# Block barriers of a graph and mixture-of-experts kernel with and without the drain of GpSimd

**Profile.** How to read it: one execution, slowest core, us unless ns; L and a number is a source line. 1 busy time by engine, 2 the same in 40 slices (tenths; PEclk the granted TensorE clock), 3 DMA queues, 4 the chain that set the end, 5 groups by cost and what they waited for, 6 DMA issues and landing times. The chain is left out here.

```text
span 6940.0 us, 113554 instructions
## 1 busy us (share of the span) xinstructions
PE 4623.5 (67%) x23328; PEld 3590.1 (52%) x23329; DVE 3284.3 (47%) x10456; ACT 2960.7 (43%) x7576; POOL 2148.9 (31%) x2057
## 2 busy tenths in 40 slices
PE   2411111366565677777777479799999998369997
PEld 1300000233323555555555479677777776369997
DVE  6511111487666666666666745533334333522222
ACT  0200000266666555555555523256655665623332
POOL 2477777300002555555555222100000000422221
PEclk8655555698767888888888589899999999589999
DMA  4377676322224656665566456547753444556665
GB/s 131 113 212 199 193 202 194 116 89 95 95 93 131 165 164 166 169 168 167 163 167 166 127 162 181 146 145 223 221 177 93 133 134 117 165 155 181 181 181 168
DMA packets 623736, 1084.57 MB, mean 156 GB/s; under 512 B 74390, under 2 KB 502093, under 8 KB 616748
## 3 DMA queue, kind: packets, MB, share of 16 engines
q1 hardware_dynamic: 504252, 733.75, 35.3%
q0 software_dynamic: 112144, 268.88, 15.3%
q10 hardware_dynamic: 7200, 80.28, 2.8%
HBM read 782.21 MB, written 309.57 MB: 157 GB/s over the span
## 5 line engine op out<-in xcount | busy, mean ns | idle before, releaser
L740 POOL DMA_INDIRECT arena<-table,arena x1664 | 1667.0, 1002 | 1909.3 <-DVE arena L877 1481.3
L686 PE MATMUL banks<-arena 128*128 128x392 bf16 x2368 | 654.0, 432 | 1198.9 <-issue 846.0
L1416 PE MATMUL banks<-parts,a_wide 128*128 128x512 f32 x4900 | 1179.9, 399 | 17.9 <-ACT a_wide L1439 17.9
L940 PE MATMUL banks<-arena 128*128 128x261 f32 x3328 | 1157.6, 487 | 0.0
L686 PEld LDWEIGHTS banks<-arena 128*128 128x128 bf16 x2368 | 342.1, 151 | 1510.6 <-issue 1470.8
L1416 PEld LDWEIGHTS banks<-parts,a_wide 128*128 128x128 f32 x4900 | 918.3, 189 | 262.9 <-ACT a_wide L1439 47.2
L1439 ACT CAST a_wide<-arena 128x896 fp32r<-128x896 f16 x700 | 658.9, 942 | 421.8 <-PE banks L1416 407.0
L709 ACT CAST arena<-banks 128x1568 f16<-128x1568 f32 x200 | 293.1, 1465 | 1261.2 <-issue 716.9
L940 PEld LDWEIGHTS banks<-arena 128*128 128x128 f32 x3328 | 701.9, 234 | 87.1
L2344 ACT ACTIVATE rings<-banks,b_sb 128x128 f32<-128x128 f32 x1296 | 370.6, 369 | 827.8 <-PE banks L2377 827.7
L658 DVE TENSOR_TENSOR arena<-arena 128x1024 bf16<-128x1024 f16 x296 | 203.9, 689 | 1083.2 <-issue 597.6
(11 more groups left out here) (367 smaller groups left out, 5313.2 us busy)
## 6 DMA issues: line engine op xcount, KB each, us to landing
arena<-counts SPq DMA_DIRECT2D x700, 224.0 KB, 2.5
arena<-in_L_ffn_W SPq DMA_DIRECT2D x114, 1024.0 KB
edge_rows<-arena SPq DMA_DIRECT2D x364, 264.0 KB
arena<-edge_rows SPq DMA_DIRECT2D x364, 264.0 KB
counts<-arena ACTq DMA_DIRECT2D x50, 1568.0 KB
arena<-in_L_ffn_w SPq DMA_DIRECT2D x64, 1024.0 KB
arena<-near_rows SPq DMA_DIRECT2D x416, 128.0 KB
expert_in<-rings SPq DMA_DIRECT2D x25, 2028.0 KB
```

The source lines that it names most:

```text
L686: last = pe.matmul(psum_all[:, bass.ds(bank, KEYS)], oh_b[:, p // LB % (OR // LB), :, p % LB], oh_k[:, p // KB % (OR // KB), :, p % KB], s ...
L740: pool.indirect_dma_start(out=got[:, r, j, :], out_offset=None, in_=table0, in_offset=bass.IndirectOffsetOnAxis(ap=src_sb[:, 2 * pair + j: ...
L940: last = pe.matmul(banks_a[u][:, 0:mw], onehot[:, u % GS, j, :], msg[:, u % RB, j, 0:mw], start=False, stop=False, skip_group_check=True)
L1416: last = pe.matmul(psum[u][:, 0:2 * D], a_wide[:, at:at + P], parts[:, a * 2 * D:(a + 1) * 2 * D], start=(a == 0), stop=(a == NT - 1))
```

**Old kernel.**

| what | value |
|---|---|
| time, median of 3 (lowest, highest) | 5560.01 us (5558.05, 5562.26) |
| profiled execution, first to last instruction | 6940.0 us |
| PE busy | 4623.5 us (67%) |
| PEld busy | 3590.1 us (52%) |
| DVE busy | 3284.3 us (47%) |
| ACT busy | 2960.7 us (43%) |
| POOL busy | 2148.9 us (31%) |
| mean granted TensorE clock | 0.815 |
| DMA | 157 GB/s over the span |

**Computes.**

```python
x = x + gat(layernorm(x), src, dst)              # 4 heads, softmax over each node's incoming edges
x = x + top1_experts(layernorm(x))               # 8 experts, capacity 1.25, relu, 256 -> 1024 -> 256
x = x + gcn_twice(layernorm(x), edge_index)      # segment sums of (x @ W)[row] * norm, relu, batch norm
x = x + top2_experts(layernorm(x))               # 8 experts, per-expert affine, gelu
```

```python
logits = xt @ Wr + br
probs = softmax(logits)
top_p, top_idx = top_k(probs, 2)
weights = top_p / top_p.sum(-1)
xe = xn[None] * ln_g[:, None] + ln_b[:, None]
y = gelu(xe @ W1 + b1) @ W2 + b2
out = (weights[:, :, None] * y_tok[top_idx]).sum(1)
```

**Patch.** The barrier in `reuse_semaphores` (`nc.all_engine_barrier()`) is as it was. Nothing else is changed; the same edit is made at all ten places where a block is opened, of which these stand for all:

```diff
@@ project
-            with nc.Block() as block:
+            with nc.Block(no_gpsimd_drain=True) as block:
```

**Outcome.** The kernel needs nearly the same time, 0.39% less.

The changed kernel takes 5538.76 us (median; 5533.52 to 5546.13), the kernel before beside it 5559.94 us. The ratio is 0.9961 with a 95% interval of 0.9950 to 0.9973: 21 us less, with 15 to 28 us inside the interval. The change is small but clear of the noise.

What follows compares the result with a forecast made beforehand. GpSimd's drains were taken to bound the kernel briefly at block ends: 4.049 + 8.056 + 6.307 = 18.4 us, four fifths of it 15 us, off 5560 us. Predicted time 5545 us, range 5535 to 5560 us.

Steps and rivals of the forecast that it cites:

- the drains held the path: Routing and expert block ends: GpSimd's drain alone holds the barrier, 4.049 and 8.056 us (routing), 4.623 and 6.307 us (expert).
- the drain can go without a new wait: Routing block ends: GpSimd has already seen its last scattered row land before its drain holds the barrier.
- the first expert block's drain would come back: Behind the first expert block: 4.623 us should reappear in the second barrier's own drain (L172), so not gained.
- the drains are shorter in an ordinary execution: Counted block ends: drains may be shorter than in the 6940 us profiled execution; four fifths taken, 15 us.
- the attention block's drain: Attention block end: 8.227 us from 3846.3, over before VectorE's last drain at 3859.8, so off the path.
- The small barriers: Small barriers elsewhere: may add 1 us, left inside the range.
- The way to a slower kernel: Next blocks' start: unfinished GpSimd work meets first transfers, weight loads collide, about 5575 us; slower by over 0.2%: chance 0.06.
- the predicted 15 us: Likeliest gain over the counted block ends: four fifths of 18.4 us.

**Why the prediction was right, and which of its steps were not.**

The main cause: at four block ends, of two routing and two expert blocks, GpSimd's drain was the last thing that the barrier of all engines waited for, and it took 4.06, 8.06, 4.63 and 6.30 us, 23.0 us together. Without it the kernel takes 21 us less (15 to 28). With the drain put back at these four ends alone the kernel took 5564.4 us against 5560.2 of the kernel before, so all of the gain was lost. With it left out there alone it took 5539.7 us, as with the whole change.

- **That the drains held the path was right.** The prediction read it from three facts: the other engines had arrived, GpSimd's scatters had landed before the drain began, and SyncE was released directly behind it. In the trace of the kernel with the drain at these four ends alone SyncE is released less than 0.2 us behind each drain of the routing blocks. In the changed kernel the distance from the last scatter to the next block's first load shrank from 6.81 to 2.72 us and from 10.98 to 2.75 us.

- **That the drain can go without a new wait was right.** GpSimd waits for the semaphores of all its scatters before it reaches the barrier, and that is what the next block's loads need. The Trainium skill ("DMA: Bandwidth & Descriptors", the section "Two DMAs through the same engine are not ordered") says that the ordering a kernel author has is the completion semaphore: once its full increment has arrived, the data has landed. By it the drain adds nothing for these scatters; the trace agrees in that GpSimd's branch behind these waits starts less than 0.2 us ahead of the drain (4735.5 and 4735.6 us, in the kernel with the drain at these four ends alone), so the drain begins when the landing has already been signalled.

- **That the first expert block's drain would come back was wrong.** The prediction left its 4.6 us out, since a call that clears semaphores and crosses a second barrier with a drain of its own follows. That drain took 48 ns in the changed kernel. The call has one more drain of GpSimd, which the prediction did not see: its first instruction, directly behind the block's barrier, and that took 117 ns. The distance from the last scatter to the next load fell from 9.57 to 4.98 us, so these 4.6 us were gained in full. The sum on the path was 23.0 us and not 18.4. The step was argued from the drain being a debt that whatever drain comes next has to pay. A kernel with explicit drains in the next blocks shows that a drain written there does take the full length behind a barrier (4.062 us directly behind the first routing block). But the drain that opens the clearing stands in the same position, with only a barrier before it, and took 117 ns in the changed kernel and 122 ns in the kernel before, where a drain of 4.6 us had just been done. So it does not pay the debt, and the clearing behind it takes 283 ns in both. Why these two instructions pay nothing, and the barrier's drain behind them finds nothing left, the runs don't tell.

- **That the drains are shorter in an ordinary execution was wrong.** The prediction took a fifth off, because the profiled execution was 25% longer than the others. A profiled execution of ordinary length, 5563.5 us, of the kernel with the drain at the four ends alone showed the same four lengths within 0.3%. The extra length of the 6940 us execution lay in other stages, mostly the attention.

- **Off the path, as said:** the attention block's drain. With that drain in place (10.6 us there) and only the four others left out, the gain was whole.

- **The small barriers:** up to 1 us was allowed for the twelve other block ends. The kernel that leaves out the drain at exactly these took 1.0010 (1.0000 to 1.0019) of the time before, so they gain nothing that can be seen.

- **The way to a slower kernel did not happen:** no collision of unfinished work with the next block's loads. Even with the drains of 4 and 8 us running at the start of the expert blocks, the kernel took 5536.5 us.

So the predicted 15 us were low for two reasons that add up: 4.6 us left out and 3.4 us taken off. 23.0 us of drains stand against 21 us measured. The time alone would not have shown this, as 15 us are the lower end of the measured interval; the lengths in the traces show it.

**What to carry to other kernels.**

A block end is worth reading instruction by instruction where GpSimd issues indirect DMAs: a sequencer's drain is in no list of busy time, and here it held all five engines for 4 to 8 us at a time. If GpSimd already waits for the completion of its transfers, leave the drain out of the barrier, or put it where nobody waits for GpSimd; both gave the same time. Here it paid only where GpSimd came last and its drain was long: of 16 block ends it was four. At the first block's end GpSimd came last too, with a drain of 46 ns.

When a profiled execution is much longer than the others, look in which stage the extra time lies before scaling a length: here the total was off by 25% and the drains by less than 0.3%.

**What the runs showed of the hardware.**

In four cases the drain's length is proportional to the number of indirect DMAs that GpSimd issued before it. Where the time since then was varied, it made no difference: after 98 scatters the drain took 8055 ns at once and 8055 ns when it came 7 us later. The four are drains that began after all of the DMAs had landed. One is in the kernel before, where the projection block's drain came after 38 gathers and took 3147 ns. The instructions of those gathers (L571) and of that block's end:

```profile
L571 POOL DMA_INDIRECT arena<-src_pad,arena x19: 939/945/947, 149.4 to 194.5; - x19
L571 POOL DMA_INDIRECT arena<-dst_pad,arena x19: 941/945/1062, 150.6 to 195.8; - x19
...
L1221 POOLq DRAIN  x3: 34/34/3147, 198.8 to 5192.3; - x3
```

The other three are the first routing block (49 scatters, 4058 ns), the first expert block (56 scatters, 4630 ns) and the second routing block (98 scatters, 8055 ns), as measured in the kernel with the drain at the four ends alone. In this order the four give 82.8, 82.8, 82.7 and 82.2 ns for each DMA. The two projection blocks without indirect DMAs took 34 ns. The second expert block does not fit: 106 scatters and 6299 ns, 59 ns for each. Where the second routing block's drain was left out as well, so that 204 scatters stood before the next one, it took 6312 ns and no more. The attention block does not fit either, with 1664 gathers. Its drain begins while the last of them are still being issued, and it ends 5.8 us behind the last gather's record in the kernel before (3848.7 and 3854.5 us) and 6.9 us in the kernel with the four drains alone left out (2487.7 and 2494.7 us), where 82.7 ns for each gather would be 138 us. So what counts is not simply the number since the last drain; the cause of this bound stays open.

Not every drain of GpSimd behaves so. The drain that opens the clearing of the semaphores comes in the changed kernel directly behind a barrier with 52, with 1664 and with 105 indirect DMAs since the last drain, and takes 118, 151 and 117 ns. In the kernel before, where drains stand ahead of it, it takes 117, 170 and 122 ns. The instructions of that call in the changed kernel:

```profile
L170 POOLq DRAIN  x4: 117/134/191, 232.0 to 4510.0; - x4
L170 POOLq EVENT_SEMAPHORE_RANGE_CLEAR  x4: 248/347/590, 232.2 to 4510.2; - x4
```

Behind such a call the count begins anew: in the kernel with the drain at the four ends alone the 1664 gathers are followed by this call and not by a long drain, and the first routing block's drain takes 4058 ns, as its 49 scatters alone would. Whether its drain or the clearing does this stays open.

The data had landed before each of the four drains, by GpSimd's own waits, so the time is not that of the transfers. The Trainium skill ("Perfetto Trace Analysis", the section "DMA Instruction — SWDGE (GPSIMD)") says that the recorded end of such an instruction is the end of the making of its descriptors and not of the data's movement. The trace agrees: the last scatter of the changed kernel's second routing block ends at 4717.4 us by its record, and GpSimd's branch behind the wait for its landing starts only at 4718.8.
